# Keys and first queries of an attention placed within SBUF instead of by way of DRAM

### Which function is being tuned?

```python
# x: (1, 4096, 256); 16 heads of 16; one expert of 8 is chosen by the means of x and x*x
def _L0_attn_ref(x, w_qkv, w_out):
    qkv = x @ w_qkv
    q, k, v = jnp.split(qkv, 3, axis=-1)
    q, k, v = (split_heads(q), split_heads(k), split_heads(v))
    scores = jnp.einsum('bhqd,bhkd->bhqk', q, k) * scale
    scores = jnp.where(causal, scores, -inf)
    weights = jax.nn.softmax(scores, axis=-1)
    out = jnp.einsum('bhqk,bhkd->bhqd', weights, v)
    return out.transpose(0, 2, 1, 3).reshape(Bx, Tx, C) @ w_out

xn = _layernorm(x, axis=-1)
x = x + _L0_attn_ref(xn, ...) + _L0_ffn_ref(xn, ...)   # ffn: base + the chosen expert
```

### What does the change do?

The columns of the queries' and keys' weights are permuted on the host, so that each slot of `stage` holds in its partitions 0 to 63 the even and in 64 to 127 the odd heads of its eight, ordered by (d, head). Keys then go straight from `stage` to `k_st`: six transfers for each slot, each from 64 partitions with 512 elements to 16 partitions with 4 heads of 512. The queries of chunk 2 go to `q_st` in the same way. Queries of the other chunks are stored to `qk_parts`, now half as large, with one transfer for each part, two for each slot; the loads of these read rows in the new order. The loads of the keys and of the first queries from DRAM are gone. A slot is free when its placing (or storing) has landed, and the first stage ends when all have.

```diff
+Q_LEFT = [sum(6 if qc == ORDER[0][0] else 2 for qc in range(c)) for c in range(NCH + 1)]
+K_PLACE = DMA * 6
...
-def load_k(sp, kept, parts_d, c):
+def place_parts(sp, dst, stage, u, parts, left):
     for par in range(2):
-        for r, part in enumerate(K_PARTS):
-            src = parts_d[(2 + part) * C:(3 + part) * C, c * CH:(c + 1) * CH]
+        for r, part in enumerate(parts):
             row = par * HALF + r * D
-            sp.dma_start(kept.k_st[row:row + D, :, c * CH:(c + 1) * CH],
-                         src.rearrange("(h two d) t -> two d h t", two=2, d=D)[par]).then_inc(kept.k_in[c], DMA)
+            sp.dma_start(dst[row:row + D], stage[par * HALF:(par + 1) * HALF, u, part, :]).then_inc(left, DMA)
...
 def load_q(sp, kept, parts_d, n):
-            src = parts_d[part * C + g * J * D:part * C + (g + 1) * J * D, qc * CH:(qc + 1) * CH]
+            src = parts_d[part * C + par * C // 2:part * C + (par + 1) * C // 2, qc * CH:(qc + 1) * CH]
             row = par * HALF + r * D
             sp.dma_start(kept.q_st[row:row + D, slot, :, :],
-                         src.rearrange("(h two d) t -> two d h t", two=2, d=D)[par]).then_inc(kept.q_in[slot], DMA)
...
+                         src.rearrange("(d h) t -> d h t", d=D)[:, 2 * g:2 * g + 2, :]).then_inc(kept.q_in[slot], DMA)
...
+def load_second_q(sp, kept, parts_d):
+    qc = ORDER[NG][0]
+    for u in range(2):
+        sp.wait_ge(kept.q_left[u], DMA * Q_LEFT[qc + 1])
     for par in range(2):
         for r, part in enumerate(Q_PARTS):
-            src = parts_d[part * C:(part + 1) * C, qc * CH:(qc + 1) * CH]
+            src = parts_d[part * C + par * C // 2:part * C + (par + 1) * C // 2, qc * CH:(qc + 1) * CH]
             row = par * HALF + r * D
...
+            sp.dma_start(kept.q_st[row:row + D, NG:2 * NG, :, :].rearrange("p s r t -> p (s r) t"),
+                         src.rearrange("(d h) t -> d h t", d=D)).then_inc(kept.first_in, DMA)
...
                     sp.wait_ge(lo_ready, c * 4 + u + 1)
-                    sp.dma_start(
-                        parts_d[(u // 2) * 2 * C:(u // 2 + 1) * 2 * C, c * CH:(c + 1) * CH]
-                        .rearrange("(s n) t -> n s t", s=2)[(u % 2) * P:(u % 2 + 1) * P],
-                        stage[:, u, :, :]).then_inc(parts_out[u], DMA)
+                    if u >= 2:
+                        at = (u - 2) * HEADS // 4
+                        place_parts(sp, kept.k_st[:, at:at + HEADS // 4, c * CH:(c + 1) * CH], stage, u, K_PARTS,
+                                    kept.k_placed[u - 2])
+                    elif c == ORDER[0][0]:
+                        place_parts(sp, kept.q_st[:, 2 * u:2 * u + 2, :, :].rearrange("p s r t -> p (s r) t"), stage, u,
+                                    Q_PARTS, kept.q_left[u])
+                    else:
+                        for part in range(2):
+                            dst = parts_d[part * C:(part + 1) * C, c * CH:(c + 1) * CH]
+                            sp.dma_start(dst.rearrange("(a b h) t -> b a h t", b=2, h=HEADS // 4)[u],
+                                         stage[:, u, part, :]).then_inc(kept.q_left[u], DMA)
...
-                if c:
-                    parts_written(c - 1)
-                    load_k(sp, kept, parts_d, c - 1)
-                    for i in range(Q_SLOTS // NG):
-                        if ORDER[i * NG][0] == c - 1:
-                            load_first_q(sp, kept, parts_d, i)
-
-            parts_written(NCH - 1)
+
+            for u in range(2):
+                sp.wait_ge(kept.q_left[u], DMA * Q_LEFT[NCH])
+                sp.wait_ge(kept.k_placed[u], K_PLACE * NCH)
...
-                    wait(act, parts_out[u], c * DMA)
+                    if u < 2:
+                        wait(act, kept.q_left[u], DMA * Q_LEFT[c])
+                    else:
+                        wait(act, kept.k_placed[u - 2], K_PLACE * c)
...
-            load_k(sp, kept, parts_d, NCH - 1)
-            for i in range(Q_SLOTS // NG):
-                if ORDER[i * NG][0] == NCH - 1:
-                    load_first_q(sp, kept, parts_d, i)
+            load_second_q(sp, kept, parts_d)
...
-                if m < Q_SLOTS:
-                    pe.wait_ge(kept.first_in[m // NG], Q_LOAD)
+                if m < NG:
+                    pe.wait_ge(kept.q_left[g // 2], DMA * Q_LEFT[qc + 1])
+                elif m < Q_SLOTS:
+                    pe.wait_ge(kept.first_in, Q_LOAD)
...
-                pe.wait_ge(k_in[at // CH], DMA * 6)
+                pe.wait_ge(kept.k_placed[g // 2], K_PLACE * (at // CH + 1))
...
-    parts_d = nc.dram_tensor("qk_parts", (4 * C, T), F16).ap()
+    parts_d = nc.dram_tensor("qk_parts", (2 * C, T), F16).ap()
...
+    qk = a["w_qkv"][:, :2 * C].reshape(C, 4, HEADS // 4, 2, D).transpose(0, 1, 3, 4, 2).reshape(C, 2 * C)
+    w_qkv = np.concatenate([qk, a["w_qkv"][:, 2 * C:]], axis=1)
```

More of the change, by code:

```diff
@@ L460, in __init__ @@
         self.cexp = sb("cexp", [P, 1])
-        self.k_in = [ctx.enter_context(nc.semaphore(f"k_in{c}")) for c in range(NCH)]
-        self.first_in = [ctx.enter_context(nc.semaphore(f"first_in{s}")) for s in range(Q_SLOTS // NG)]
+        self.k_placed = [ctx.enter_context(nc.semaphore(f"k_placed{u}")) for u in range(2)]
+        self.q_left = [ctx.enter_context(nc.semaphore(f"q_left{u}")) for u in range(2)]
+        self.first_in = ctx.enter_context(nc.semaphore("first_in"))
         self.q_in = [ctx.enter_context(nc.semaphore(f"q_in{s}")) for s in range(Q_SLOTS)]
@@ L488, in load_q @@
         for r, part in enumerate(Q_PARTS):
-            src = parts_d[part * C + g * J * D:part * C + (g + 1) * J * D, qc * CH:(qc + 1) * CH]
+            src = parts_d[part * C + par * C // 2:part * C + (par + 1) * C // 2, qc * CH:(qc + 1) * CH]
             row = par * HALF + r * D
             sp.dma_start(kept.q_st[row:row + D, slot, :, :],
-                         src.rearrange("(h two d) t -> two d h t", two=2, d=D)[par]).then_inc(kept.q_in[slot], DMA)
-def load_first_q(sp, kept, parts_d, i):
-    qc = ORDER[i * NG][0]
+                         src.rearrange("(d h) t -> d h t", d=D)[:, 2 * g:2 * g + 2, :]).then_inc(kept.q_in[slot], DMA)
[3 more added lines that the diff above has]
+        sp.wait_ge(kept.q_left[u], DMA * Q_LEFT[qc + 1])
     for par in range(2):
         for r, part in enumerate(Q_PARTS):
-            src = parts_d[part * C:(part + 1) * C, qc * CH:(qc + 1) * CH]
+            src = parts_d[part * C + par * C // 2:part * C + (par + 1) * C // 2, qc * CH:(qc + 1) * CH]
             row = par * HALF + r * D
-            sp.dma_start(kept.q_st[row:row + D, i * NG:(i + 1) * NG, :, :].rearrange("p s r t -> p (s r) t"),
-                         src.rearrange("(h two d) t -> two d h t", two=2, d=D)[par]).then_inc(kept.first_in[i], DMA)
+            sp.dma_start(kept.q_st[row:row + D, NG:2 * NG, :, :].rearrange("p s r t -> p (s r) t"),
+                         src.rearrange("(d h) t -> d h t", d=D)).then_inc(kept.first_in, DMA)
 def layernorm_projections(nc, io, scratch, kept):
@@ L585, in layernorm_projections @@
         lo_ready = sem("lo_ready")
-        parts_out = [sem(f"parts_out{n}") for n in range(4)]
         v_psum = sem("v_psum")
@@ L624, in load_expert @@
                 sp.dma_start(brow[R:R + 1, :], io["conv_b"][bass.ds(expert, 1), :]).then_inc(expert_in, DMA)
-            def parts_written(c):
-                for u in range(4):
-                    sp.wait_ge(parts_out[u], DMA * (c + 1))
             for c in range(3):
@@ L881, in sem @@
             return ctx.enter_context(nc.semaphore(name))
-        q_st, v_sb, k_in, q_in = kept.q_st, kept.v_sb, kept.k_in, kept.q_in
+        q_st, v_sb, q_in = kept.q_st, kept.v_sb, kept.q_in
         w_out, ident, mask, on, rest = kept.w_out, kept.ident_b, kept.mask, kept.on, kept.rest
@@ L1271, in by_halves @@
         return np.tile(m.reshape(2, HALF, P).transpose(1, 0, 2).reshape(HALF, 2 * P), (2, 1))
+    qk = a["w_qkv"][:, :2 * C].reshape(C, 4, HEADS // 4, 2, D).transpose(0, 1, 3, 4, 2).reshape(C, 2 * C)
+    w_qkv = np.concatenate([qk, a["w_qkv"][:, 2 * C:]], axis=1)
     arrays = {
         "x": a["x"].reshape(T, C),
-        "w_qkv": a["w_qkv"],
+        "w_qkv": w_qkv,
         "w_out": w_out.reshape(NP * P, C),
```

### What does the profiler show before the change?

How to read it: one execution, slowest core, us unless ns; L and a number is a source line. 1 busy time by engine, 2 the same in 40 slices (tenths; PEclk the granted TensorE clock), 3 DMA queues, 4 the chain that set the end, 5 groups by cost and what they waited for, 6 DMA issues and landing times.

```text
span 1564.4 us, 38813 instructions
## 1 busy us (share of the span) xinstructions
PE 1478.5 (95%) x15058; PEld 530.2 (34%) x15058; DVE 1378.1 (88%) x1693; ACT 1244.3 (80%) x2496; POOL 125.7 (8%) x197
## 2 busy tenths in 40 slices
PE   6989999999999999999999999999999999999987
PEld 3655234432232323233232332333323323333433
DVE  6538999889999999989999999999999999999842
ACT  4542885369898989989899988999888988988774
POOL 0002111200000000000000000000000000000112
PEclk9999999989999999999999999999999999999998
DMA  4997001210000000010000000000000001000000
GB/s 143 188 201 135 22 14 47 79 50 2 7 2 7 2 7 2 7 34 1 7 2 7 7 29 7 7 8 2 17 24 7 7 2 34 12 6 9 30 5 25
DMA packets 50176, 46.89 MB, mean 30 GB/s; under 512 B 7494, under 2 KB 49608, under 8 KB 49992
## 3 DMA queue, kind: packets, MB, share of 16 engines
q1 hardware_dynamic: 48762, 43.28, 11.8%
q10 hardware_dynamic: 1234, 1.13, 0.2%
HBM read 27.35 MB, written 16.78 MB: 28 GB/s over the span
## 4 chain that ended last, share of the span: by engine, by line
PE 73%; DVE 13%; ACT 4%; issue 2%; POOL 0%; POOLq 0%; ACTq 0%; DVEq 0%
PE acc L1066 31%; PE s L1008 18%; PE s L1033 17%; DVE maxes L1173 11%; ACT probs L1107 4%; PE s L1023 2%; PE s L1047 2%; PE s L1014 1%; PE s L1049 1%; PE s L1039 1%; DVE mrows L1205 1%; DVE o_t L1211 0%; DVE negmax L1194 0%; DVE mparts L1200 0%; DVE mparts L1199 0%
## 5 line engine op out<-in xcount | busy, mean ns | idle before, releaser
L1107 ACT ACTIVATE probs<-s 128x512 f32<-128x512 f32 (+3 forms) x2304 | 1168.6, 559 | 179.1 <-PE s L1033 123.4
L1173 DVE TENSOR_REDUCE maxes<-s 128x2 f32<-128x1024 f32 (+3 forms) x1152 | 1225.0, 1124 | 60.1 <-PE s L1014 27.5
L1066 PE MATMUL acc<-probs,v_sb 128*17 128x256 f32 (+2 forms) x8704 | 663.5, 384 | 5.7 <-DVE o_t L1211 5.5
L1033 PE MATMUL s<-q_st,k_st 50*128 50x512 f16 (+3 forms) x2304 | 431.0, 370 | 37.0 <-ACT probs L1107 34.5
L1008 PE MATMUL s<-k_st,q_st 48*128 48x512 f16 (+3 forms) x2304 | 429.3, 370 | 18.8 <-DVE maxes L1173 13.5
L1008 PEld LDWEIGHTS s<-k_st,q_st 48*128 48x128 f16 x2304 | 118.7, 93 | 408.4 <-issue 403.4
L1066 PEld LDWEIGHTS acc<-probs,v_sb 128*17 128x17 f32 x8704 | 153.7, 96 | 261.5 <-issue 211.4
L1033 PEld LDWEIGHTS s<-q_st,k_st 50*128 50x128 f16 x2304 | 111.7, 93 | 256.2 <-ACT probs L1107 224.4
L1144 POOL TENSOR_SCALAR_AFFINE_SELECT probs<-probs 128x512 f32<-128x512 f32 x128 | 81.6, 637 | 1075.4 <-ACT probs L1107 1075.1
L1014 PE MATMUL s<-mask,ident_b 64*128 64x128 bf16 x1024 | 72.3, 218 | 0.0
L857 PE MATMUL qk_ps<-late,wqkv 128*128 128x512 f32 x128 | 61.6, 626 | 4.3 <-DVE stage L811 3.1
(11 more groups left out here) (81 smaller groups left out, 322.2 us busy)
## 6 DMA issues: line engine op xcount, KB each, us to landing
qk_parts<-stage SPq DMA_DIRECT2D x32, 256.0 KB, 3.9
k_st<-qk_parts SPq DMA_DIRECT2D x48, 128.0 KB, 5.9
q_st<-qk_parts SPq DMA_DIRECT2D x144, 32.0 KB
x_sb<-in_x SPq DMA_DIRECT2D x8, 512.0 KB, 8.2
x_again<-in_x SPq DMA_DIRECT2D x32, 128.0 KB, 2.3
rest_scratch<-feed SPq DMA_DIRECT2D x32, 128.0 KB, 1.7
late<-rest_scratch SPq DMA_DIRECT2D x8, 512.0 KB, 3.9
out<-late SPq DMA_DIRECT2D x32, 128.0 KB, 1.7
```

The source lines that it names most:

```text
L1033: mm(s2[:, (b + par) % SCORE_BANKS, q0:CH], k_at(SM, par, 2 * g + r, kc * CH + i * P, P), q_at(SM, par, n, r, q0, CH - q0), start=True, st ...
L1066: last = mm(acc[32 * j:32 * j + VW, a:b], v_sb[:, kc * NT + i, g * J + j, :], probs[:, mu % PROBS, j, a:b], start=(pos == 0 and a == q0), ...
L1107: nc.scalar.activation(probs[:, mu % PROBS, j, q0:CH], s2[:, b % SCORE_BANKS, q0:CH], ACT.Exp, scale=scale).then_inc(drained, 1)
L1173: v.tensor_reduce(out=dst, in_=s1[:, slot:slot + 2, 0:n], axis=AX.X, op=ALU.max).then_inc(s1_read, 1)
```

### How long did it take before?

| what | value |
|---|---|
| measured, median of 3 | 1567.03 us (1563.68 to 1568.26) |
| the profiled execution, time | 1566.14 us |
| the profiled execution, span | 1564.4 us |
| granted clock of TensorE, mean | 0.983 |
| busy: TensorE / VectorE / ScalarE / GpSimd | 95% / 88% / 80% / 8% |
| first stage | from 0 to about 116 us |
| DMA engines' mean share 40 to 140 us | 1.0, at 172 to 209 GB/s |
| `qk_parts<-stage` | 32 transfers of 256 KB, median 3.9 us to landing |
| `k_st<-qk_parts` | 48 transfers of 128 KB, median 5.9 us to landing |

### What was expected?

The prediction took TensorE to bound the first stage, with transfers at their limit beside it; about 5 us regained from slot waits and 4 us lost at the stage's end gave about -1 us, 1566.0 us, range 1560 to 1571 us.

### What happened to the run time?

Run time went up by 0.76%.

| kernel | median us | ratio to before, 95% interval | profiled execution: span | second stage begins at | span behind that |
|---|---|---|---|---|---|
| before | 1567.93 | | 1564.4 | 116.18 | 1448.2 |
| changed | 1581.77 | 1.0076 [1.0041, 1.0111] | 1585.1 | 126.58 | 1458.5 |

The change makes the kernel 13.8 us slower by the medians, 11.9 by the ratio. The profiled execution of the changed kernel (1586.81 us) is one of its longer ones; they lie between 1574.86 and 1586.81 us, so 13.8 us is a difference of medians within that spread, and the interval of the ratio allows 6 to 17 us.

A forecast was written before the change was run, and what follows sets the result against it.

The forecast's parts named there:

- 1 us faster was forecast: Whole kernel: -5 + 4, about -1 us, to 1566.0 us; chances faster 0.27, same 0.60, slower 0.13.
- TensorE sets the pace of the first stage: Projections of the eight chunks: TensorE sets the pace, while ScalarE, VectorE and the queue have time to spare.
- a chunk without waits takes 11.2 us: First stage: a chunk takes about 11.2 us where no transfer is waited for.
- the DMA engines are full: First stage: transfers run at the limit beside TensorE; staging slots came free late four times, 9.8 us of waits.
- an issue was priced at 0.47 us: First stage's queue: sixteen issues a chunk at 0.47 us, about 7.5 us with the load of x, inside 11.2 us.
- the 4 to 5 us that were to come back: First stage: without the keys' trip through DRAM the waits for a slot should go, giving back 4 to 5 us.
- The stage's end was forecast 3.5 to 4 us later: First stage's end: twelve placings, 5.6 us of issues, and their landing start the attention stage 3.5 to 4 us later.
- the wait for their landing: First stage's end: the landing of the last twelve placings is waited for, about 2.5 us more.
- Behind it nothing changes: After the first stage: query loads keep their size, 2.8 us of issues disappear, the plan of work stays.
- The rival named in the forecast: First stage: transfers run no faster than the trips they replace, slot waits double, end lands later, 1575 us; slower 0.13.

### Why was the prediction wrong: the issuing queue, not the transfers, sets the stage?

The measured outcome: 1.0076 of the time before (13.8 us slower by the medians, 11.9 by the ratio), where 1 us faster was forecast. The main cause is the issuing queue of SyncE: 10.7 us of issues in an ordinary chunk of 11.2 us and 15.7 us in chunk 2 left it late at the end of the first stage, where twelve more issues and their landing had to pass. With the same bytes moved between the same places, and six of a chunk's twelve placings of keys issued by GpSimd instead, the kernel took 1573.35 us against 1581.77 us, its waits for a staging slot fell from 27.2 to 6.5 us, and the first stage ended at 119.45 us against 126.58 us.

- **The forecast that TensorE sets the pace of the first stage, that a chunk without waits takes 11.2 us, and that the DMA engines are full** was right for the kernel before. Moving fewer bytes did unload the engines: their mean share fell from 1.0 to between 0.39 and 0.59 from 40 to 140 us, and a placing of 64 KB landed in 2.6 us.
- **The step that failed: an issue was priced at 0.47 us, giving the queue 7.5 us of work in a chunk of 11.2.** That price, from start to start, was that of loads from DRAM to SBUF (six in 2.81 us). A placing from SBUF to SBUF takes 0.60 us to issue and 0.63 us from start to start, and thirty small transfers added at the end of the kernel before gave the same: 0.59 to 0.60 us for all forms within SBUF, 0.43 for strided rows from DRAM. The stores, split in two by the new row order, went from 0.36 us for one to 0.60 us for each of two. The queue's work was 10.7 us in a chunk, still inside 11.2 but with 0.5 us to spare and not 3.7, and 15.7 us in chunk 2, whose queries are placed as well, a chunk that the forecast did not cost by itself. The lag was never made up: the first placing of chunk 2 went out 6.1 us after its slot was ready, the first store of chunk 3 7.6 us, that of chunk 7 still 4.4 us, while from 50 us on the queue issued for 62 us almost without a pause. How much of the lag is due to chunk 2 and how much to the chunks ahead of it was not separated by a run.
- **Therefore the 4 to 5 us that were to come back did not.** The waits for a slot changed their cause, from slow transfers to late issues, and grew from 9.8 to 27.2 us. TensorE's pace hardly changed by it: the first slot of the last chunk was written at 104.08 us, before at 104.13. But the expert's load stands in the same queue, and went out 5.0 us later, at 113.82 us and not at 108.82. With half of the keys' placings on GpSimd the first slot of the last chunk was written at 102.94 us, only 1.2 us earlier than before: there the placings of chunk 2's queries, still all on SyncE, held slots for 5.7 us, so most of the forecast gain stayed lost. A kernel that stores and reloads these queries as before was not tried.
- **The stage's end was forecast 3.5 to 4 us later for its own work; the mechanism was right and undersized.** Twelve placings took 7.64 us and not 5.6, which is 3.75 us more than what stood there before, and the wait for their landing (2.3 us, where 2.5 was forecast) is 1.65 us longer than the pause that stood there before: 5.4 us. With the lag of 5.0 us, the end moved by 10.4 us. Putting back one store for each slot (0.47 us in the median there, in place of two of 0.60) made the kernel 5.1 us faster than the changed one: the expert's load went out 4.7 us earlier by that kernel's own start, and the end work was the same 7.63 us.
- **"Behind it nothing changes" left out TensorE's clock, a term that was not in the sum.** The later end leaves TensorE idle for most of the stretch from 113 to 127 us. The table of stretches shows it; the kernel before, then the changed one, 10 us each, granted clock in the number behind the bracket:

```profile
120.00:130.00 10.00, 9.81 (x40) 0.84 1.15 160
130.00:140.00 10.00, 9.62 (x46) 1.00 0.94 195
```

```profile
120.00:130.00 10.00, 3.29 (x10) 0.50 0.35 109
130.00:140.00 10.00, 10.00 (x26) 0.50 0.52 119
140.00:150.00 10.00, 9.79 (x46) 0.97 0.23 72
```

  A clock of 0.50 is 1.2 GHz, 1.00 is 2.4. Before, the second stage began at the low level too, but was back after about 6 us; in two executions of the changed kernel it ran at 0.50 for 10 and 13 us. With matmuls that nobody reads in the idle stretch the clock behind it was 1.00, and the kernel took 1578.89 us against 1583.15 us beside it: 4.3 us by the medians, 3.2 by the means, 4.8 in the two profiled executions. The executions overlap, so the size is known only roughly. With half of the placings on GpSimd, where the second stage began at 119.45 us, the clock was back at 1.00 after about 7 us. The Trainium skill ("TensorE: Matmul & The Clock Gate", "What's actually happening") says that the gate has just these two states and that activity releases it; the traces agree, 0.50 and 1.00.
- **The sum as measured**: 10.4 us by the later end and about 4 us by the clock make 14.4 us, against 13.8 us of the medians, whose interval is 6 to 17 us. So the closeness of the two proves little. The same reading from the spans of the profiled executions: span less the start of the second stage.

| kernel | second stage begins | span behind it |
|---|---|---|
| before | 116.18 us | 1448.2 us |
| six placings of a chunk issued by GpSimd | 119.45 us | 1448.4 us |
| one store for each slot | 130.93 us (start of the kernel 9.0 us late) | 1448.1 us |
| fourteen matmuls in the idle stretch | 127.95 us | 1447.7 us |
| changed, second profile | 126.54 us | 1452.5 us |
| changed, first profile | 126.58 us | 1458.5 us |

  The second stage's own work is unchanged: 1448 us in four kernels, of which the one with GpSimd was caught in its shortest execution. The changed kernel's own two profiles differ by 6 us there. In the longer one the clock was at 0.50 not only after the barrier but also through most of 322 to 348 us (the kernel before: most of 311 to 325 us). Nothing shows that this part belongs to the change. Of 42 executions of the kernel before, 27 took under 1570 us, with mean granted clocks of 0.980 to 0.985, and 15 took 1571.88 to 1578.15 us, 13 of them with 0.974 to 0.978: it has longer executions at a lower clock too, and how many of them fall among six moves a median by some us.
- **The rival named in the forecast, that transfers from 64 into 16 partitions are slow**, gave a time (1575 us) nearer to the measured one, and slots did come late and the end moved, but the reason is one that the runs rule out: a placing landed in 2.6 us, where the store and the load that it replaces took 3.9 and 5.9. The Trainium skill states the other side in "DMA: Bandwidth & Descriptors", "Rules for kernel authors": spreading issues over engines saves only the sequencer's issue time, not bandwidth. Here that issue time was what the stage waited for, and 8.4 us of the medians came back, although the placings landed more slowly (3.7 and 3.9 us against 2.6).

### What carries over to other kernels?

When a change replaces few large transfers by many small ones, cost the queue that issues them as an engine of its own: number of issues times the issue time of that very form, for the heaviest chunk, not the mean one, and look at what else stands behind them in the same order. Read the price from an issue with the same kinds of ends: here the 0.43 us of strided DRAM rows did not hold within SBUF, where an issue took 0.60 us. A stage that ends later with TensorE idle can also pay in clock: here roughly 4 us on top of 10.

### What did the runs show of the hardware?

- The issue time of a plain transfer on SyncE's queue went with its form more than with its bytes: 0.36 us for 256 KB from 128 partitions to DRAM, 0.60 us for 128 KB in the split row order, 0.60 us for 48 or 64 KB within SBUF, 0.43 us for 48 KB from strided DRAM rows, 0.59 us for the same from rows one behind the other. The form alone does not fix it: the 256 KB store took 0.36 us in the median in the kernel before and 0.47 us in the changed kernel with that store put back. The load of the second queries (128 KB from DRAM) went from 0.43 to 0.60 us by nothing but the order of its rows. What in the form decides it stays open.
- GpSimd issued its placings in 0.51 us each (median), less than SyncE's 0.60. From issue to landing they took 3.7 us, SyncE's in the same run 3.9. The Trainium skill ("DMA: Bandwidth & Descriptors", "Issuing engine by pattern") calls the path of SyncE and ScalarE generally the faster one; for these placings this run shows the reverse.
- After an idle stretch the clock came back to 1.00 after quite different times of full work: about 6 us in the kernel before, 7 with half of the placings on GpSimd, 10 and 13 us in two executions of the changed kernel, 20 us with twelve matmuls in the idle stretch.
- In one profiled execution a small load at the very start landed late, and TensorE's first matmul came 10.7 us later than in the changed kernel (22.06 us against 11.34). The first store went out 9.0 us later. The code of that start is the same in both, and what delayed the loads is not known.
